# A flamingo block on one core: key weights on SyncE's queue, moved weight links, and a last group that takes its last six chunks by row halves

## The chip, the cores and the metric

The kernel runs on one core of a Trainium2 chip. The core's engines run side by side, each through its own list of instructions in order: TensorE (PE, with its weight loads PEld), VectorE (DVE), ScalarE (ACT), GpSimd (POOL), and SyncE (SP), which here only issues transfers. They wait for one another by semaphores. The metric is the device time of one execution in microseconds (us), as the median of several runs; lower is better.

## The reference

`x` is (8, 100, 128) and the context (8, 1444, 64). For every batch element:

```
h   = layernorm(x)
q   = h @ Wq          (16 heads of 64)
k,v = ctx @ Wk, ctx @ Wv
att = softmax(q k^T / 8) v
x   = x + tanh(g0) * (att @ Wo + bo)
h   = layernorm(x)
g,u = fp4(h) @ fp4(w_gate)^T, fp4(h) @ fp4(w_up)^T
x   = x + tanh(g1) * fp4(silu(g) * u) @ fp4(w_down)^T
```

`fp4` rounds every block of 16 numbers to the eight magnitudes 0, 0.5, 1, 1.5, 2, 3, 4, 6 times a scale of the block.

## The kernel before

**Tiling.** A group is one batch element and eight of its sixteen heads, so there are 16 groups (0 to 15). Its 800 rows are 8 heads by 100 queries. Keys are multiplied into the queries (`A` is Wq times Wk, `q` is A times the transposed input `xT`), values into the output weights (`vo`). A group's 1444 keys are twelve chunks of 120 or 121. A group has 24 slots; in a slot PE makes the scores of one chunk for one half of the rows (400 columns, halves k = 0 and 1) in one of two score banks, with two products (L874, L875), and ACT takes their exponential into `probs` (L715). Score slot s waits for the exponential of slot s - 2 (L863). `probs` has six buffers.

**Attn blocks.** `attn_pair` (L877) multiplies two chunks of `probs` with the context, for one row half, into `attn`; twelve such blocks make a group, `PV_SLOTS` says behind which slot each stands. `pv_done` counts them.

**Row sums.** The softmax's denominators are sums over the chunks. DVE adds some chunks into `acc_v` (L1044), POOL the others into `acc_p` (L562); `add_last` joins the two. PE then sums over the keys of a chunk (`sum`, L810), and `proj` (L817) multiplies `attn_sb`, ACT's copy of `attn` (L697), with `vo`. ACT scales each head by its reciprocal sum and POOL adds the heads. This work on a group is done in the slots of the next group; for the last group it is done after the last slot, by `finish`, where DVE scales and adds the heads itself (`last_heads`).

**Row maxima.** The shift of a group's scores comes from maxima of products that PE makes for the next group during this one (`max`, L803; 21 of them) and that DVE reduces (L1022). `max_tiles` (L1055) joins them, PE turns the result (`shift`, L806), and DVE writes it beside the low part of the queries (`q_ls`). All of PE's smaller products go through a ring of four PSUM banks, in the order of `ring_keys`; a product waits until the one four places earlier has been read.

**Start and finish.** The start loads weights on the queues of SP and ACT, makes A, q and the first twelve maxima, and puts products of constants without use (`keep_warm`, L847) between them to keep PE busy; the same is done twice in `finish`. After the head sums `finish` does layer norm, the nine links of `fp4`, the gate, up and down products and the store, one after the other.

**Weights.** The three FFN weights are rounded to fp4 on the chip in nine links, at the slots of groups 0 to 2 that `W_LINK_SLOTS` names for DVE and, for links 3 and 7, at the chunks that `W_POOL_AT` names for POOL; PE transposes them (`wT`) in group 2.

## Time and profile before

| what | value |
|---|---|
| time, three runs | 558.51 us median (556.88 to 558.65) |
| profiled execution | 559.11 us, its span 557.3 us |
| mean granted clock of TensorE | 0.986 of full speed |
| busy, share of the span | PE 97%, DVE 78%, ACT 56%, POOL 51% |
| span of the slots, group 0's first score to the last | 27 to 530 us |

The span is from the first to the last instruction. A busy PE is not a PE at its peak, since matmuls are pipelined and their ends modelled. A row of the timeline has its start, its length, engine and line, and in brackets how long the engine had stood idle and what ended that. PE runs a product in fp32 as two records, so that a count of records there is twice that of the products.

### The profile page before, as it was taken

The page shows a single profiled execution, that of the slowest core. Times are in us where ns is not written, and L with a number is a line of the kernel's source. Part 1 is how long each engine was busy: PE and PEld are TensorE (multiplying, and loading weights), DVE is VectorE, ACT ScalarE, POOL GpSimd, SP SyncE. Part 2 cuts the span into 40 slices and gives each one's busy share as a digit, 9 for nine tenths or more (in the row PEclk, how much of TensorE's full clock was granted, in tenths as well). Part 3 has the DMA queues.
Part 4 walks back from the last instruction along what each step waited for, and adds up shares of the span by engine and source line. Part 5 has one row for each costly group of instructions (what it writes and reads, how often), then busy time and mean ns, then how long its engine had stood idle before and what let it go on. Part 6 is the DMA issues. An engine that isn't in the chain of part 4 may idle for free.

```text
span 557.3 us, 8219 instructions
## 1 busy us (share of the span) xinstructions
PE 538.3 (97%) x2765; PEld 322.3 (58%) x2765; DVE 436.3 (78%) x752; ACT 313.2 (56%) x723; POOL 286.2 (51%) x264
## 2 busy tenths in 40 slices
PE   6989899989999999999999999999999999999985
PEld 3555565646556565646556565756556565745542
DVE  3668778888786978889796988789796988777665
ACT  4166545665567645675567654675567654545511
POOL 3109077483726566294726566294726566193800
PEclk8999899999999999999999999999999999999997
DMA  8402000120001100120010200120000100000000
GB/s 199 93 2 54 1 1 1 31 54 2 0 28 30 32 1 1 36 53 1 2 29 22 38 1 2 32 56 2 0 28 5 28 1 1 5 0 1 2 4 4
DMA packets 10017, 12.28 MB, mean 22 GB/s; under 512 B 4144, under 2 KB 7736, under 8 KB 9976
## 3 DMA queue, kind: packets, MB, share of 16 engines
q1 hardware_dynamic: 8728, 8.79, 6.4%
q0 software_dynamic: 560, 2.59, 3.0%
q10 hardware_dynamic: 688, 0.39, 0.3%
q8 instruction: 22, 0.36, 0.3%
q14 instruction: 19, 0.16, 0.1%
HBM read 11.35 MB, written 0.41 MB: 21 GB/s over the span
## 4 chain that ended last, share of the span: by engine, by line
PE 90%; DVE 5%; issue 1%; ACT 1%; DMA 1%; ACTq 0%; POOL 0%; DVEq 0%
PE attn L891 28%; PE scores L874 19%; PE ring L803 13%; PE scores L875 12%; PE ring L817 5%; PE ring L810 4%; PE ring L783 3%; DVE max L1022 2%; PE ring L823 2%; PE attn L847 1%; PE ring L831 1%; PE ring L806 1%; DMA wkT<-in_WkT 1%; PE ring L827 0%; DVE acc_v L1044 0%
## 5 line engine op out<-in xcount | busy, mean ns | idle before, releaser
L715 ACT ACTIVATE probs<-scores 120x400 f32<-120x400 f32 (+1 forms) x384 | 185.4, 505 | 159.8 <-PE scores L875 157.4
L1022 DVE TENSOR_REDUCE max<-ring 116x1 f32<-116x482 f32 (+2 forms) x336 | 203.8, 652 | 65.0 <-PE ring L803 63.5
L562 POOL TENSOR_TENSOR acc_p<-acc_p,probs 120x800 f32<-120x800 f32 x79 | 153.2, 1939 | 66.7 <-ACT probs L715 61.6
L891 PE MATMUL attn<-probs,ctx_n 120*64 120x400 f32 (+1 forms) x768 | 171.6, 526 | 0.2 <-ACT probs L715 0.2
L874 PE MATMUL scores<-q_hh,k_hl 128*120 128x400 f32 (+1 forms) x384 | 154.8, 403 | 0.8 <-DVE q_ls L1026 0.7
L874 PEld LDWEIGHTS scores<-q_hh,k_hl 128*120 128x120 f32 (+1 forms) x384 | 69.9, 182 | 126.7 <-ACT probs L715 90.8
L875 PE MATMUL scores<-q_ls,k_h 71*120 71x400 f32 (+1 forms) x384 | 133.3, 347 | 0.0
L803 PE MATMUL ring<-k_hl,q_hh 128*116 128x482 f32 (+2 forms) x336 | 113.2, 407 | 1.3 <-ACT q_hh L608 0.8
L875 PEld LDWEIGHTS scores<-q_ls,k_h 71*120 71x120 f32 (+1 forms) x384 | 70.6, 184 | 4.0 <-issue 0.2
L891 PEld LDWEIGHTS attn<-probs,ctx_n 120*64 120x64 f32 (+1 forms) x768 | 38.0, 134 | 52.7 <-issue 32.7
L803 PEld LDWEIGHTS ring<-k_hl,q_hh 128*116 128x116 f32 (+1 forms) x336 | 58.9, 179 | 11.9 <-DVE max L1022 3.0
L631 ACT ACTIVATE head_out<-ring,rsum 100x128 f32<-100x128 f32 x120 | 37.6, 367 | 30.7 <-PE ring L817 29.0
L1044 DVE TENSOR_TENSOR acc_v<-acc_v,probs 120x800 f32<-120x800 f32 x48 | 48.9, 1019 | 4.8 <-ACT probs L715 4.1
L501 POOL TENSOR_TENSOR stats<-stats,eps 100x1 f32<-100x1 f32 x16 | 3.0, 189 | 86.5 <-DVE stats L984 86.5
L521 POOL TENSOR_TENSOR head_out<-head_out 100x512 f32<-100x512 f32 (+2 forms) x45 | 43.4, 965 | 2.4
L562 POOL TENSOR_TENSOR acc_p<-probs 121x800 f32<-121x800 f32 x16 | 30.1, 1884 | 19.3 <-ACT probs L715 19.3
L608 ACT ACTIVATE q_hh<-ring 64x400 fp32r<-64x400 f32 x64 | 31.9, 498 | 10.7 <-PE ring L783 9.5
L817 PE MATMUL ring<-vo,attn_sb 128*100 128x128 f32 x256 | 33.3, 273 | 0.0
L817 PEld LDWEIGHTS ring<-vo,attn_sb 128*100 128x100 f32 x256 | 30.7, 166 | 1.6 <-issue 0.7
L413 POOL TENSOR_TENSOR e_gate<-e_gate,ones 100x352 f32<-100x352 f32 x7 | 6.7, 962 | 47.8 <-ACT gate L664 47.8
L1004 DVE TENSOR_TENSOR q_ls<-ring,q_hh 64x400 fp32r<-64x400 f32 x32 | 18.3, 571 | 9.0 <-ACT q_hh L608 8.2
L810 PEld LDWEIGHTS ring<-ones,acc_v 121*100 121x100 f32 x256 | 25.0, 168 | 0.4
(128 smaller groups left out, 478.1 us busy)
## 6 DMA issues: line engine op xcount, KB each, us to landing
ctx_n<-in_ctx SPq DMA_DIRECT2D x8, 360.0 KB
ctxT<-in_ctxT SPq DMA_DIRECT2D x7, 361.0 KB, 4.0
k_hl<-in_ctxT POOLq DMA_DIRECT2D x7, 361.0 KB, 4.8
wvT<-in_WvT SPq DMA_DIRECT2D x2, 256.0 KB, 5.4
wo<-in_L_xattn_Wo SPq DMA_DIRECT2D x1, 512.0 KB, 6.6
x_in<-in_x SPq DMA_DIRECT2D x8, 50.0 KB
out<-y_out SPq DMA_DIRECT2D x8, 50.0 KB
ctxT<-in_ctxT SPq DMA_DIRECT2D x2, 180.5 KB, 4.5
```

The costliest lines, as they stand in the source:

```text
L521: pool.tensor_tensor(head_out[0:N, 0:n, :], head_out[0:N, 0:n, :], head_out[0:N, n:2 * n, :], ALU.add).then_inc(head_done, 1)
L562: pool.tensor_tensor(acc_p[0:r, t.g % 2, :], left, probs[0:r, c % PROBS, :], ALU.add).then_inc(sum_p, 1)
L631: op = act.activation(head_out[0:N, h, :], ring[0:N, bank, i * D:(i + 1) * D], ACT.Copy, scale=rsum[0:N, h:h + 1])
L715: act.activation(probs[0:r, c % PROBS, k * HALF:(k + 1) * HALF], scores[0:r, slot % SCORE_BANKS, 0:HALF], ACT.Exp).then_inc(probs_full, 1)
L803: mm = pe.matmul(dst[0:rows, 0:b - a], q_hh[:, (t.g + 1) % 2, tile * TROWS:tile * TROWS + rows], k_hl[par][:, a:b], start=True, stop=True)
L810: mm = pe.matmul(dst[0:N, h:h + 1], acc_v[0:CROWS[0], (t.g + 1) % 2, h * N:(h + 1) * N], ones[0:CROWS[0], 0:1], start=True, stop=True)
L817: mm = pe.matmul(dst[0:N, i * D:(i + 1) * D], attn_sb[:, h * N:(h + 1) * N], vo[:, HG * ((t.g + 1) % 2) + 2 * i + k, :], start=True, stop= ...
L874: pe.matmul(dst, k_hl[par][:, a:a + r], q_hh[:, half, cols], start=True, stop=False)
L875: pe.matmul(dst, k_h1[par][0:C + TILES, a:a + r], q_ls[0:C + TILES, half, cols], start=False, stop=True).then_inc(scores_full, 1)
L891: mm = pe.matmul(attn[64 * i:64 * i + C, k, 0:HALF], ctx_n[0:r, par, c, :], probs[0:r, c % PROBS, k * HALF:(k + 1) * HALF], start=(j == 0) ...
L1022: dve.tensor_reduce(max3[0:rows, tile, part:part + 1], src[0:rows, 0:MAXC[part + 1] - MAXC[part]], AX.X, ALU.max).then_inc(free, 1)
L1044: dve.tensor_tensor(acc_v[0:r, t.g % 2, :], left, probs[0:r, c % PROBS, :], ALU.add).then_inc(sum_v, 1)
```

## The change

1. At the start, the transfer of one half of the key weights moves from ACT's queue, where it was the second of three, to SP's, behind the first input.
2. `keep_warm` gets a width; at the start its products have 256 columns instead of 512, and there are two instead of three ahead of the fourth maximum. In `finish` there are seven and eight instead of six and six.
3. The maxima of group 0 (`FIRST_MAX_SLOTS`), the weight links and the weight transposes get other slots.
4. In the last group chunks 6 to 11 are taken first all for row half 0 (slots 12 to 17) and then all for half 1 (18 to 23). The attn blocks stand two by two, and those of half 0 come ahead of half 1. DVE joins the sums of chunks 0 to 5 in slot 13 and adds the other six chunks by halves; POOL adds only chunks 1 and 2. The row sums, the projection and the first four heads of half 0 are done inside the group (slots 20 to 23), the rest in `finish`.
5. In `finish` the gate's exponential and the add behind it are done by halves, and the last link of `fp4` in parts of 256 and 96.

The diff's core:

```
-LAST_SUM_V, LAST_SUM_P = [0, 3, 6, 9, 10, 11], [1, 2, 4, 5, 7, 8]
+LAST = GROUPS - 1
+LAST_SUM_V, LAST_SUM_P = [0, 3, 4, 5], [1, 2]
+HALVED = CHUNKS // 2
+LAST_ADDS = [6, 7, 8, 9, 10, 11]
+LAST_JOIN_SLOT = 13
...
-LAST_FFN_SLOTS = {**FFN_SLOTS, 19: ('hT', 0), 20: ('hT', 1), 22: ('down', 0)}
-W_SLOTS = {(2, slot): ('wT', i) for i, slot in enumerate((5, 13, 16, 17, 18, 21))}
+LAST_FFN_SLOTS = {**FFN_SLOTS, 20: ('hT', 0), 21: ('hT', 1), 22: ('down', 0)}
+W_SLOTS = {(2, 3): ('wT', 0), (2, 14): ('wT', 1), (2, 15): ('wT', 2), (2, 16): ('wT', 3), (2, 19): ('wT', 4), (2, 20): ('wT', 5)}
...
-WARM = [2, 6, 6]
-START_WARM = {('max', 0): 2, ('max', 1): 3, ('shift', 0): 0, ('late', 0): 0, ('score', 0): 2}
...
+LAST_ADD_SLOTS = {14: (6, 0), 15: (7, 0), 16: (8, 0), 17: (9, 0), 18: (10, 0), 19: (11, 0), 20: (6, 1), 21: (7, 1), 22: (8, 1), 23: (9, 1)}
+LAST_PV_SLOTS = [5, 5, 9, 9, 13, 13, 17, 17, 19, 22, 23, 24]
+LAST_POST_SLOTS = {21: ("lsum", 0), 22: ("lproj", 0)}
+LAST_COPY_SLOT, LAST_HEADS_SLOT = 20, 23
+WARM = [2, 7, 8]
+START_WARM = {('max', 0): 2, ('max', 1): 2, ('shift', 0): 0, ('late', 0): 0, ('score', 0): 2}
...
-FIRST_MAX_SLOTS = {7: 1, 8: 2, 10: 1, 11: 3, 12: 2, 13: 2, 14: 2, 16: 2, 18: 3, 20: 3}
+FIRST_MAX_SLOTS = {8: 3, 9: 2, 10: 3, 12: 2, 13: 1, 14: 2, 15: 2, 18: 5, 19: 1}
...
-W_LINK_SLOTS = {(0, 22): 0, (1, 3): 1, (1, 5): 2, (1, 7): 4, (1, 15): 5, (1, 23): 6, (2, 0): 8}
-W_POOL_AT = {(1, 1): 3, (1, 11): 7}
+W_LINK_SLOTS = {(0, 22): 0, (1, 2): 1, (1, 6): 2, (1, 7): 4, (1, 8): 5, (1, 13): 6, (1, 21): 8}
+W_POOL_AT = {(1, 4): 3, (1, 6): 7}
...
-FINISH = [("proj", 0), ("sum", 0), ("proj", 1), ("zT", 0), ("gate", 0), ("up", 0), ("hT", 0), ("hT", 1), ("down", 0)]
+FINISH = [("sum", 1), ("proj", 1), ("zT", 0), ("gate", 0), ("up", 0), ("hT", 0), ("hT", 1), ("down", 0)]
...
+    if g == LAST and slot >= 2 * HALVED:
+        return HALVED + slot % HALVED, slot // HALVED - 2
...
+    if g == LAST and c >= HALVED:
+        return (1 + k) * HALVED + c + 1
...
+def pv_order(g):
+
+    blocks = [(j, k) for j in range(CHUNKS // 2) for k in range(2)]
+    if g == LAST:
+        return blocks[:HALVED] + sorted(blocks[HALVED:], key=lambda block: block[1])
+    return blocks
...
+        def last_add(c, k):
+            done = LAST_ADDS.index(c) if c != "all" else len(LAST_ADDS)
+            return Turn(LAST).count(ADDS_V, len(LAST_SUM_V) + len(LAST_ADDS) * k + done)
...
+            sp.dma_start(wkT[0:C, 0:4, 0, :], WkT[0:C, 0:4, :]).then_inc(qk_in[0], 16)
...
-                    act.activation(e_gate[0:N, :], src[0:N, 0:F], ACT.Exp, scale=-1.0)
+                    if t.g == GROUPS:
+                        for half in range(2):
+                            cols = slice(half * F // 2, (half + 1) * F // 2)
+                            act.activation(e_gate[0:N, cols], src[0:N, cols], ACT.Exp, scale=-1.0).then_inc(last_exp, 1)
+                    else:
+                        act.activation(e_gate[0:N, :], src[0:N, 0:F], ACT.Exp, scale=-1.0)
...
-            act.dma_start(wkT[0:C, 0:4, 0, :], WkT[0:C, 0:4, :]).then_inc(qk_in[0], 16)
...
-                act.wait_ge(pv_done, t.count(12, k - 1))
+                act.wait_ge(pv_done, t.count(12, -3 * (1 - k) if t.g == GROUPS else k - 1))
...
+                    if t.g == LAST and slot == LAST_COPY_SLOT:
+                        copy_attn(Turn(GROUPS), 0)
...
-                    pe.wait_ge(sum_v, own_adds(t, 0) + 1)
-                    for h in range(HG):
+                    if t.g == GROUPS:
+                        pe.wait_ge(sum_v, last_add("all", k))
+                    else:
+                        pe.wait_ge(sum_v, own_adds(t, 0) + 1)
+                    for h in range(HG) if t.g < GROUPS else range(4 * k, 4 * k + 4):
...
-            def keep_warm(times, dst):
+            def keep_warm(times, dst, n=512):
 
                 for _ in range(times):
-                    pe.matmul(dst, ident[:, :], ones[:, 0:1].to_broadcast([128, 512]), start=True, stop=True)
+                    pe.matmul(dst[:, 0:n], ident[:, :], ones[:, 0:1].to_broadcast([128, n]), start=True, stop=True)
...
-                keep_warm(START_WARM.get(key, 0), attn[:, 0, :])
+                keep_warm(START_WARM.get(key, 0), attn[:, 0, :], 256)
...
-                return PV_SLOTS if g else FIRST_PV_SLOTS
+                return LAST_PV_SLOTS if g == LAST else PV_SLOTS if g else FIRST_PV_SLOTS
...
+            def last_heads(k):
+                t = Turn(GROUPS)
                 par = t.parity(-1)
+                at = [(Turn(LAST), ("lproj", 0)), (t, ("proj", 1))][k]
+                bank, n = at[0].ring(at[1])
+                wait_reads(dve, [(Turn(LAST), ("lsum", 0)), (t, ("sum", 1))][k])
+                if k == 0:
+                    dve.wait_ge(head_done, Turn(LAST).count(4, 0))
+                dve.wait_ge(ring_full[bank], n)
                 for i in range(4):
+                    h, chain = 4 * k + i, i % 2
+                    if h == 5:
+                        first_bank, first_n = Turn(LAST).ring(("lproj", 0))
+                        dve.wait_ge(ring_free[first_bank], first_n)
+                    elif h == 7:
+                        dve.wait_ge(last_done[1], 2)
+                    elif h >= 2:
+                        dve.wait_ge(last_done[chain], h // 2)
+                    part = ring[0:N, bank, i * D:(i + 1) * D]
+                    if h == 1:
+                        op = dve.tensor_scalar(head_out[0:N, 0, :], part, rsum[0:N, h:h + 1], None, ALU.mult)
+                    else:
+                        total = (y[0:N, par, :], head_out[0:N, 0, :])[chain]
+                        op = dve.scalar_tensor_tensor(out=total, in0=part, scalar=rsum[0:N, h:h + 1], in1=total, op0=ALU.mult, op1=ALU.add)
+                    op.then_inc(ring_free[bank] if i == 3 else last_done[chain], 1)
+                if k == 1:
+                    dve.wait_ge(last_done[0], 4)
+                    wait_reads(dve, at)
+                    dve.tensor_tensor(y[0:N, par, :], y[0:N, par, :], head_out[0:N, 0, :], ALU.add).then_inc(head_done, 4)
...
+            def add_half(c, k):
+                r, cols = CROWS[c], slice(k * HALF, (k + 1) * HALF)
+                dve.wait_ge(probs_full, Turn(LAST).count(SLOTS, scored(LAST, c, k)))
+                dve.wait_ge(sum_v, last_add(c, k))
+                dve.tensor_tensor(acc_v[0:r, LAST % 2, cols], acc_v[0:r, LAST % 2, cols], probs[0:r, c % PROBS, cols], ALU.add).then_inc(sum_v, 1)
...
+                    if t.g == LAST and slot in LAST_ADD_SLOTS:
+                        add_half(*LAST_ADD_SLOTS[slot])
+                    if t.g == LAST and slot == LAST_JOIN_SLOT:
+                        add_last(Turn(GROUPS))
+                    if t.g == LAST and slot == LAST_HEADS_SLOT:
+                        last_heads(0)
...
-                add_last(t, 1)
-                dve.wait_ge(probs_full, t.count(SLOTS, 0))
-                dve.wait_ge(sum_v, own_adds(t, 0))
-                dve.tensor_tensor(acc_v[0:CROWS[-1], 1, :], acc_v[0:CROWS[-1], 1, :], probs[0:CROWS[-1], (CHUNKS - 1) % PROBS, :], ALU.add).then_inc(sum_v, 1)
+                for c in (10, 11):
+                    add_half(c, 1)
...
-                        swiglu(dve, t, 0)
-                        dve.wait_ge(hid_done, 3 * t.batch() - 2)
+                        for half in range(2):
+                            cols = slice(half * F // 2, (half + 1) * F // 2)
+                            dve.wait_ge(last_exp, half + 1)
+                            dve.tensor_tensor(e_gate[0:N, cols], e_gate[0:N, cols], ones[0:N, 0:1].to_broadcast([N, F // 2]), ALU.add).then_inc((last_one, hid_done)[half], 1)
+                        dve.wait_ge(last_one, 1)
                         sigmoid(t, 0)
                         sigmoid(t, 1)
                         swiglu(dve, t, 2)
-                        for link in range(LINKS):
+                        for link in range(LINKS - 1):
                             h_fp4_link(t, link)
+                        dve.wait_ge(hq4, LINKS * t.batch() - 1)
+                        for a, b in ((0, 256), (256, F)):
+                            n = (b - a) // BLOCK
+                            wide = f_small[0:N, 0, a // BLOCK:b // BLOCK].rearrange("p (n o) -> p n o", o=1).to_broadcast([N, n, BLOCK])
+                            mag, dst = [w[0:N, a:b].rearrange("p (n k) -> p n k", k=BLOCK) for w in (f_abs, h_fp4)]
+                            dve.tensor_tensor(dst, mag, wide, ALU.mult).then_inc(hq4, 1)
```

In the start, PE's rows of before from the q products (`xT,a_all`) to the fourth maximum (`k_hl,q_hh`); `ones,ident` are the keep-warm products:

```order
L783 MATMUL ring<-xT,a_all 128x100 x4
L847 MATMUL attn<-ones,ident 128x512 x2
L803 MATMUL ring<-k_hl,q_hh 116x482 x3
L841 MATMUL attn<-wkT,wqT 128x128 x4
L847 MATMUL attn<-ones,ident 128x512 x3
L803 MATMUL ring<-k_hl,q_hh 116x482 x3
```

The same of the change:

```order
L820 MATMUL ring<-xT,a_all 128x100 x4
L887 MATMUL attn<-ones,ident 128x256 x2
L840 MATMUL ring<-k_hl,q_hh 116x482 x3
L881 MATMUL attn<-wkT,wqT 128x128 x4
L887 MATMUL attn<-ones,ident 128x256 x2
L840 MATMUL ring<-k_hl,q_hh 116x482 x3
```

The batch ahead of the first maximum and the one ahead of the fourth got half as wide, and the second also shorter.

DVE in group 1, from the group's first own add to the join of the maxima; the rows with `w_` are the weight links. Before:

```order
L1044 TENSOR_TENSOR acc_v<-probs 121x800
L1022 TENSOR_REDUCE max<-ring 116x1 x8
L1022 TENSOR_REDUCE max<-ring 104x1
L395 TENSOR_SCALAR w_t<-w_t 128x1120
L1022 TENSOR_REDUCE max<-ring 104x1 x2
L1055 TENSOR_REDUCE maxes<-max 116x7
L1026 TENSOR_TENSOR q_ls<-shift_mask,ring 7x812
L1044 TENSOR_TENSOR acc_v<-acc_v,probs 120x800 x2
L397 SCALAR_TENSOR_TENSOR w_abs<-w_abs,w_t 128x1120
```

Of the change, from link 5 (the second `w_t`) to the same place:

```order
L424 TENSOR_SCALAR w_t<-w_t 128x1120
L1071 TENSOR_REDUCE max<-ring 116x1
L1094 TENSOR_TENSOR acc_v<-probs 121x800
L1071 TENSOR_REDUCE max<-ring 116x1 x3
L426 SCALAR_TENSOR_TENSOR w_abs<-w_abs,w_t 128x1120
L1071 TENSOR_REDUCE max<-ring 116x1 x5
L1071 TENSOR_REDUCE max<-ring 104x1 x3
L1112 TENSOR_REDUCE maxes<-max 116x7
```

Link 6 (`w_abs<-w_abs,w_t`) stood behind the group's maxima and its two adds, and now stands among the maxima; link 5 moved from the last maxima to ahead of the first own add.

PE in the last group, from slot 21 to the keep-warm products; `probs,ctx_n` are attn blocks (two products each), `ones,acc_v` the row sums, `vo,attn_sb` the projections, `downT,hT` and `ident,h_fp` the FFN of the batch element before. Before:

```order
L891 MATMUL attn<-probs,ctx_n 64x400 x2
L874 MATMUL scores<-q_hh,k_hl 120x400
L875 MATMUL scores<-q_ls,k_h 120x400
L831 MATMUL ring<-downT,hT 100x128 x3
L891 MATMUL attn<-probs,ctx_n 64x400 x2
L874 MATMUL scores<-q_hh,k_hl 120x400
L875 MATMUL scores<-q_ls,k_h 120x400
L891 MATMUL attn<-probs,ctx_n 64x400 x4
L817 MATMUL ring<-vo,attn_sb 100x128 x4
L810 MATMUL ring<-ones,acc_v 100x1 x8
L817 MATMUL ring<-vo,attn_sb 100x128 x4
```

Of the change, from slot 21 (its scores stand in the row ahead) on:

```order
L867 MATMUL ring<-ident,h_fp 96x100
L850 MATMUL ring<-ones,acc_v 100x1 x4
L914 MATMUL scores<-q_hh,k_hl 120x400
L915 MATMUL scores<-q_ls,k_h 120x400
L871 MATMUL ring<-downT,hT 100x128 x3
L857 MATMUL ring<-vo,attn_sb 100x128 x4
L931 MATMUL attn<-probs,ctx_n 64x400 x2
L914 MATMUL scores<-q_hh,k_hl 120x400
L915 MATMUL scores<-q_ls,k_h 120x400
L931 MATMUL attn<-probs,ctx_n 64x400 x4
L850 MATMUL ring<-ones,acc_v 100x1 x4
L857 MATMUL ring<-vo,attn_sb 100x128 x4
```

Half of the row sums and one projection moved in front of slots 22 and 23, and behind the last score stand two attn blocks, four row sums and one projection.

## Rows read from the trace of the kernel before

**Rows 1.** The page: the chain that ended last, share of the span by engine

```profile
PE 90%; DVE 5%; issue 1%; ACT 1%; DMA 1%; ACTq 0%; POOL 0%; DVEq 0%
```

**Rows 2.** Chain in order of time, start of the kernel: start us, us, what

```profile
1.91 5.27 DMA wkT<-in_WkT
...
11.33 3.46 PE attn L847 x4
...
16.82 2.59 PE attn L847 x6
...
19.66 5.20 DVE max L1022 x9
...
25.62 1.92 PE attn L847 x4
```

**Rows 3.** Timeline, start: start us, us, engine line op out<-in xcount [idle before]

```profile
1.18 0.70 ACTq L674 DMA_DIRECT2D wkT<-in_WkT  x1
...
11.37 1.01 ACT L608 ACTIVATE q_hh<-ring 64x400 fp32r<-64x400 f32 x2 [4.05 <-PE ring L783]
...
15.23 1.79 DVE L1022 TENSOR_REDUCE max<-ring 116x1 f32<-116x482 f32 x3 [3.73 <-PE ring L803]
...
16.94 1.15 DVE L1004 TENSOR_TENSOR q_ls<-ring,q_hh 64x400 fp32r<-64x400 f32 x2
```

**Rows 4.** Windows: stretch, us, busy by engine (PE to POOL), clock, DMA share, GB/s

```profile
9.30:11.30 2.00, 1.97 (x9) 2.00 (x10) 1.97 (x3) 0.00 (x0) 0.00 (x0) 0.50 1.08 253
...
14.80:16.00 1.20, 1.20 (x6) 0.98 (x6) 0.77 (x2) 0.00 (x0) 0.66 (x2) 0.62 1.17 299
...
60.00:64.00 4.00, 4.00 (x16) 2.75 (x15) 2.73 (x3) 1.48 (x3) 0.00 (x0) 0.57 0.01 4
```

**Rows 5.** Timeline of POOL, DVE and PE in group 0

```profile
42.21 1.89 POOL L562 TENSOR_TENSOR acc_p<-probs 121x800 f32<-121x800 f32 x1 [6.94 <-ACT probs L715]
...
42.55 2.40 DVE L1044 TENSOR_TENSOR acc_v<-probs 121x800 f32<-121x800 f32 x1 [0.28 <-ACT probs L715]
...
55.98 1.79 DVE L1022 TENSOR_REDUCE max<-ring 104x1 f32<-104x482 f32 x3 [0.63 <-PE ring L803]
...
58.19 0.36 PE L806 MATMUL ring<-ident,maxes 116*7 116x116 f32 x2 [1.45 <-DVE maxes L1055]
...
59.87 1.42 PE L891 MATMUL attn<-probs,ctx_n 120*64 120x400 f32 x4
```

**Rows 6.** Timeline of DVE in group 1: maxima, and weight link 6

```profile
84.47 2.36 DVE L1022 TENSOR_REDUCE max<-ring 116x1 f32<-116x482 f32 x4 [0.59 <-PE ring L803]
...
93.32 1.32 DVE L397 SCALAR_TENSOR_TENSOR w_abs<-w_abs,w_t 128x1120 f32<-128x1120 f32 x1
```

**Rows 7.** Timeline of PE and DVE, last group and the head sums behind it

```profile
520.47 0.89 PE L891 MATMUL attn<-probs,ctx_n 120*64 120x400 f32 x4
...
522.22 0.89 PE L891 MATMUL attn<-probs,ctx_n 120*64 120x400 f32 x4
...
530.00 1.56 PE L891 MATMUL attn<-probs,ctx_n 120*64 120x400 f32 x8
...
531.29 0.99 DVE L1135 TENSOR_TENSOR acc_v<-acc_v,probs 120x800 f32<-120x800 f32 x1
...
532.51 1.49 PE L810 MATMUL ring<-ones,acc_v 121*100 121x1 f32 x16
...
533.86 1.10 PE L817 MATMUL ring<-vo,attn_sb 128*100 128x128 f32 x8
...
537.03 0.29 DVE L969 TENSOR_TENSOR y<-y,head_out 100x128 f32<-100x128 f32 x1
```

**Rows 8.** Timeline of DVE and PE in the finish

```profile
544.29 0.53 DVE L413 TENSOR_TENSOR e_gate<-e_gate,ones 100x352 f32<-100x352 f32 x1 [2.55 <-ACT gate L664]
...
552.14 0.73 PE L827 MATMUL ring<-ident,h_fp 100*128 100x100 f32 x3 [2.98 <-DVE h_fp L401]
...
553.36 1.57 PE L831 MATMUL ring<-downT,hT 128*100 128x128 f32 x6 [0.49 <-ACT hT L671]
```

More of the change, by code:

```diff
@@ L734, in finish @@
             def finish(t):
-                copy_attn(t, 0)
                 copy_attn(t, 1)
@@ L1009, in ring_use @@
                 kind, k = key
-                if kind not in ("A", "max", "first", "shift", "late", "sum", "down"):
+                if kind not in ("A", "max", "first", "shift", "late", "sum", "lsum", "down"):
                     return
```

47 lines of the change are left out of this document (18 added, 29 removed).

## The prediction, made before the change was run

> **What bounds the kernel now.** I read the page first: its chain of work that ended last is TensorE (PE) for 90% and VectorE (DVE) for 5% [rows 1]. So almost everything that PE does counts, and time can be won only where PE does work that nobody needs, where it waits, or where its clock is low. I then read the chain in order of time for the start [rows 2], the timeline around it [rows 3] and the granted clock by stretches [rows 4], the end of group 0 [rows 5], group 1 for the moved weight links [rows 6], and the last group with its finish [rows 7, 8]. The profiled execution took 559.11 us, of which 557.3 are the span; the median of the three runs is 558.51. I make the sum against 559.11 and take the difference off the median. About 0.3% (1.7 us) is what a measurement here can tell from no change.
>
> **The start.** The chain goes: the last piece of wkT lands at 1.91 + 5.27 = 7.18, the A and q products, four keep-warm records of 3.46 us, three maxima, the second A products, then 2.59 us of keep-warm, nine DVE maxima of 5.20 in all, and 1.92 of keep-warm ahead of the first score [rows 2].
>
> *The DMA.* wkT's second piece was the third transfer on ACT's queue and was issued at 1.91, behind one issued at 1.18 that took 0.70 to issue [rows 2, 3]. Now the other piece goes second on SP, and this one takes the 1.18 place: 0.73 earlier. The first A product waits for all three transfers, so I take 0.7; bounds 0 (landing set by the DMA engines, not by the issue) and 0.7. The same insertion puts ctxT and every later load of SP one issue later, some 0.7 by the issue of that size [rows 3]; copy_k has work to spare, since q's copies begin only after the q products, at 11.37 [rows 3].
> The Trainium skill, "DMA: Bandwidth & Descriptors", section "Issuing engines are not separate DMA queues", says that transfers issued from several engines run on the same 16 DMA engines, so that a second queue saves only the sequencer's issue time. The DMA share, 1.08 still in the stretch from 9.3 to 11.3 [rows 4], is that of full engines, so by that rule the gain could be 0 and the sum below 0.7 smaller; this is a rival.
>
> *The keep-warm products.* They go from 512 to 256 columns, and from three to two ahead of the fourth maximum. The first batch falls from 3.46 to 1.73. q's copies end at 11.37 + 1.01 = 12.38 [rows 3], with 0.7 off 11.7, before the shorter batch ends (11.33 - 0.7 + 1.73 = 12.4), so nothing else takes its place: the first DVE maximum starts 2.4 earlier, at 12.8 instead of 15.23. From there DVE has three maxima (1.79) and split_q (1.15) [rows 3] before the fourth maximum's bank is free: 12.8 + 1.79 + 1.15 = 15.7. On PE the second A products and one third of the 2.59 (0.86) must also fit. Here the clock matters: the level is 1.2 GHz from 9.3 on (0.50) and rises to 2.4 GHz inside 14.8 to 16.0 (mean 0.62, so near 15.7) [rows 4], after PE had been busy without a gap since the q products. If it rises as late again, the maxima and A products run at half speed and PE gets to the fourth maximum near 17.0; if earlier, DVE's 15.7 decides. Before, that point was 16.82 + 2.59 less some overlap, 18.8. So 1.9 to 3.1 from both edits; I take 2.5. The nine maxima behind it are DVE's pace and move as they are. The last batch, 1.92, halves, and the chain has this batch there and not DVE's shift [rows 2], so 0.9 more. Start: 3.4, with bounds 2.4 (A no earlier, late rise) and 4.0.
>
> **Group 0.** PE waited 1.45 at 58.19 for DVE's maxima, and the level then fell: attn rows of 1.42 instead of 0.89, mean clock 0.57 in 60 to 64 [rows 4, 5, 7]. The new table lets the last six maxima go in slots 18 and 19 instead of 18 and 20, so that DVE's gap of 0.63 ahead of 55.98 closes. The first DVE add also moves behind five maxima; before, it took 2.40, since POOL's add from 42.21 to 44.10 held it; 0.99 is its usual time [rows 5, 7], and maxima queued behind it filled the four ring banks. With two more maxima done ahead of it PE should be held some 0.3 less. Gain on the wait: 0.63 + 0.3 = 0.9, leaving about 0.5. If the wait is that short I expect that the level holds. A mean of 0.57 over four us, with PE busy throughout [rows 4], is 4 x (1 - 0.57) = 1.7 us of full-speed work lost. Bounds 0.8 (level falls anyway) and 3.2 (no wait, no fall); I take 2.6.
>
> **Groups 1 and 2, the weight links.** All links stay; they move. Link 6, 1.32 [rows 6], goes from the end of group 1, where DVE has no maxima, to slot 13, between them. There DVE had a gap of 0.59 before a run of four maxima [rows 6], and the four ring banks then fill, so PE waits: 1.32 - 0.59 = 0.7, and more if POOL holds the two-input operation as in rows 5. Link 5 leaves the same stretch, but only after those maxima. I take a loss of 1.0; bounds 0 and 2.0. The transposes of the weights are the same in number and shape and PE pays them in any slot: 0.
>
> **The last group.** Two edits pull against each other.
> *Inside.* Row sums and projection of the first half (half of 1.49, and 1.10 less overlap, about 1.6 together [rows 7]) now stand between the scores. PE has no free time there, so they delay the last block by 1.6. Doubling attn blocks saves: two slots with one block take 522.22 - 520.47 = 1.75; the pair behind the last score takes 1.56 where two alone take 2 x 0.89 [rows 7]. That is about 0.25 for each of four doubles, 1.0. But four scores in a row outrun ACT: a score bank is free again only when the exponential two slots back is done, which I put at 0.3 for each of two runs of four, 0.6 (an estimate without a row of its own; 0 to 1.2). And ACT's attn copy and hT copies stand ahead of slot 22: 0.4, guessed alike. The last block ends about 1.6 later, near 533.2 instead of 531.56.
> *Behind it.* Before, from 531.56 to the last head sum at 537.03: 5.5. Now only one half-width add (0.6), half the row sums (0.75), one projection (1.0) and four head operations remain: about 3.1 from the last block. So 533.2 + 3.1 = 536.3, a gain of 0.7. DVE must add twelve half chunks, each with a wait on the one before, at about 0.6 (half of 0.99 and the overhead): 7.2, where POOL's three adds are gone. If DVE is late, PE's first row sums wait: bounds -1.0 and 1.6.
>
> **The finish.** The gate's add started at 544.29 behind exp and gate copy [rows 8]; it now waits for its own half exp only, two adds follow one another, and the reciprocals start about 0.4 earlier. The split of the last h link gives hT's first part 0.1. hT and down ran at the low level (0.73 and 1.57) after PE had been idle for 2.98 [rows 8]; two more keep-warm products and the shorter DVE chain leave about 1.0 idle (a product is two records, and four records took 3.46 at the low level [rows 2], so 0.87 a product at the high one), and I expect the level to hold: half of 2.3, about 0.9 on the path. Last group and finish: 0.7 + 0.4 + 0.1 + 0.9 = 2.1; bounds -0.7 and 3.0.
>
> **Sum.** 3.4 + 2.6 - 1.0 + 2.1 = 7.1. 559.11 - 7.1 = 552.0, and from the median 558.51 - 7.1 = **551.4 us**. All least bounds together give 2.4 + 0.8 - 2.0 - 0.7 = 0.5 (558.0), all best 4.0 + 3.2 + 3.0 = 10.2 (548.3).
>
> **Rivals.**
> 1. *DVE becomes the bound of the last group* (0.20). Twelve adds in a chain, the h links and POOL's head sums, which hold a DVE operation with two inputs as in rows 5: PE waits for the first row sums and the group loses 1.0 instead of gaining 0.7; nothing else differs, 553.1. For it: DVE's order puts seven half adds and the last two h links into slots 14 to 20. Against: POOL's three adds leave.
> 2. *The level falls all the same* in group 0 and at the end (0.15): 1.7 + 0.9 back, 554.0. For it: some wait is left in both places. Against: the wait is about a third of what it was.
> 3. *The DMA saves nothing* (0.10): 0.7 back, 552.1.
> 4. *Slower* (0.05): the shorter keep-warm products leave PE idle enough that it is still at 1.2 GHz when group 0 scores. From 15.7 to 27.5 PE was nearly always busy at the high level [rows 2, 4]; at half speed this costs up to 10, against 7.1 gained: about 561. It decides if the rise comes so much later than 15.7 that more than 8.8 us is lost (7.1 and the 1.7 of the measurement). Against: PE's work stays gapless from the q products to the third batch.
> 5. *No change* (0.04): gains of the start are taken back by a wait that is fixed in time, such as a load. Against: no wait of PE for a DMA is left behind 7.2 in the chain.
>
> **How the numbers follow.** The forecast has 0.46, with 550 to 553 for itself. Low end of the range: the forecast with the better bounds of the start, of group 0 and of the finish, 0.6 + 0.6 + 0.9 less, 549.3, taken to 549.0. High end: rivals 1 and 2 together with a loss of 2.0 in group 1, 551.4 + 1.7 + 2.6 + 1.0 = 556.7, taken in to 556.0 since all three together are unlikely. Rivals 1 to 3 are all faster by over 1.7 (below 556.8); with a little off for rivals joined, faster 0.88, within 0.3% 0.07, slower 0.05.
>
> **What would show it.** Start: A's first product near 6.5, the first max near 12.8, the first score about 3.4 earlier. Group 0: wait before the shift product under 0.9 and a clock of 1.00 throughout. Group 1: a new wait of PE for maxima near slot 15. Last group: the last block about 1.6 later in its group, the last head sum 0.7 earlier. Finish: clock 1.00 until the last product. A level that stays low at the start, or first row sums that wait for DVE, would make it wrong.

## The result, and the profile after

| | before | change |
|---|---|---|
| time, median of ten runs | 557.08 us | 547.99 us |
| profiled execution | 559.11 us | 548.18 us |
| its span | 557.3 us | 546.4 us |
| mean granted clock | 0.986 | 1.000 |

The ratio is 0.9843, with a 95% interval of 0.9812 to 0.9873: faster by 1.6%. The forecast was 551.4 with a range of 549.0 to 556.0, so the sign was right and the size too small: 547.99 lies below even the 548.3 to which all its best bounds add up. Executions of one kernel differ by several us, since the level of TensorE's clock falls in other places each time, and the ratios leave out those over 1.5% above the fastest of their kernel (the 567.6 here, and one of e7 below at 1144.8 with a mean clock of 0.454). The ten runs of before reach from 555.3 to 559.2 with one at 567.6; nine of the change lie from 546.9 to 548.7 and one, with a mean clock of 0.987, at 553.6.

I compare the two profiled executions at points that both programs have. The last column is what the prediction's terms add up to there.

| point | before | after | earlier by | predicted |
|---|---|---|---|---|
| A's first product | 7.22 | 5.47 | 1.75 | 0.7 |
| first DVE maximum | 15.23 | 11.10 | 4.13 | 2.4 |
| first score | 26.97 | 21.33 | 5.64 | 3.4 |
| shift product, group 0 | 58.19 | 51.18 | 7.01 | 4.3 |
| shift product, group 1 | 89.31 | 81.27 | 8.04 | 5.0 |
| shift product, group 2 | 122.34 | 113.83 | 8.51 | 5.0 |
| shift product, group 14 | 499.60 | 491.11 | 8.49 | 5.0 |
| last add of the head sums | 537.03 | 527.69 | 9.34 | 5.7 |
| gate's add | 544.29 | 534.46 | 9.83 | 6.1 |
| end of the span | 557.3 | 546.4 | 10.9 | 7.1 |

Of the 3.8 that the prediction lacked, 2.2 come at the start, 0.5 by group 0's shift product, 0.8 in groups 1 and 2, where the weight links were to cost 1.0, and 0.3 at the end. Groups 3 to 14 changed by 0.02.

The chain of after, start of the kernel (start us, us, what; the counterpart of [rows 2]):

```profile
1.75 3.75 PE attn L887 x4
```

It begins with PE's warm products; the transfer is no longer in it. The timeline of the same stretch of after (L881 is A, L820 the q products, L887 keep-warm, L914 the scores; the counterpart of [rows 3]):

```profile
1.18 0.70 ACTq L709 DMA_DIRECT2D wkT<-in_WkT  x1
1.21 0.69 SPq L462 DMA_DIRECT2D wkT<-in_WkT  x1
1.95 0.86 SPq L463 DMA_DIRECT2D ctxT<-in_ctxT  x1
5.47 1.96 PE L881 MATMUL ring<-wkT,wqT 128*128 128x128 f32 x8
8.38 1.11 PE L820 MATMUL ring<-xT,a_all 128*128 128x100 f32 x8 [0.95 <-DVE a_all L1067]
9.32 1.06 PE L887 MATMUL attn<-ones,ident 128*128 128x256 f32 x4
11.10 1.79 DVE L1071 TENSOR_REDUCE max<-ring 116x1 f32<-116x482 f32 x3 [0.56 <-PE ring L840]
14.01 3.96 PE L840 MATMUL ring<-k_hl,q_hh 128*116 128x482 f32 x9 [0.74 <-DVE q_ls L1053]
21.33 0.41 PE L914 MATMUL scores<-q_hh,k_hl 128*121 128x400 f32 x1
```

A begins as the warm products end at 5.5. A, the q products and the first score of before:

```profile
7.22 1.16 PE L841 MATMUL ring<-wkT,wqT 128*128 128x128 f32 x8 [1.58 <-DMA wkT<-in_WkT]
9.33 2.00 PE L783 MATMUL ring<-xT,a_all 128*128 128x100 f32 x8 [0.95 <-DVE a_all L1018]
26.97 0.74 PE L874 MATMUL scores<-q_hh,k_hl 128*121 128x400 f32 x1
```

The lengths of the products tell the level. In before A took 1.16, at the high level, and the q products behind it 2.00: the level had risen and fell again. In after A took 1.96, so the level was still low, but the q products took 1.11: it had risen by then and stayed. A's lead of 1.75 is therefore 0.95 at the q products, and what comes on top behind them is due to the level and the shorter keep-warm products. The windows of after (columns as in [rows 4]) show it high there and in group 0:

```profile
9.30:11.30 2.00, 1.79 (x9) 1.25 (x9) 1.44 (x3) 1.73 (x4) 0.63 (x1) 1.00 0.98 245
60.00:64.00 4.00, 4.00 (x30) 2.65 (x27) 3.16 (x7) 1.16 (x3) 1.88 (x1) 1.00 0.00 0
```

The shift products of groups 0, 1 and 2 of after: the wait of 1.45 in group 0 [rows 5] is gone, and one of 1.28 stays in group 2.

```profile
51.18 0.36 PE L843 MATMUL ring<-ident,maxes 116*7 116x116 f32 x2
81.27 0.36 PE L843 MATMUL ring<-ident,maxes 116*7 116x116 f32 x2
113.83 0.36 PE L843 MATMUL ring<-ident,maxes 116*7 116x116 f32 x2 [1.28 <-DVE maxes L1112]
```

The end of after (the counterpart of [rows 7, 8]): last attn blocks, row sums, the last add, the gate's adds, hT and down.

```profile
522.83 1.56 PE L931 MATMUL attn<-probs,ctx_n 120*64 120x400 f32 x8
524.54 0.84 PE L850 MATMUL ring<-ones,acc_v 121*100 121x1 f32 x8
527.69 0.29 DVE L1018 TENSOR_TENSOR y<-y,head_out 100x128 f32<-100x128 f32 x1
534.46 0.59 DVE L1212 TENSOR_TENSOR e_gate<-e_gate,ones 100x176 f32<-100x176 f32 x2 [2.05 <-ACT e_gate L696]
542.09 0.45 PE L867 MATMUL ring<-ident,h_fp 100*128 100x100 f32 x3 [0.53 <-DVE h_fp L1224]
543.11 0.87 PE L871 MATMUL ring<-downT,hT 128*100 128x128 f32 x6 [0.57 <-ACT hT L706]
```

The last block ends at 524.39 instead of 531.56, so it lost 8.49 - 7.17 = 1.3 inside the group, and the work behind it is 2.2 shorter. hT and down run at the high level (0.45 and 0.87 against 0.73 and 1.57).

### The profile page after: what moved, and what is told of

Read it like the earlier page. It is cut to its first block, busy times and chain, and to the rows that moved or that the text cites. A ratio compares the mean times of both kernels' runs of the same rounds, so it can differ in the third digit from the quotient of the medians.

```text
span 546.4 us, 8243 instructions
## 1 busy us (share of the span) xinstructions
PE 532.9 (98%) x2769; PEld 320.1 (59%) x2769; DVE 439.4 (80%) x765; ACT 313.1 (57%) x724; POOL 280.0 (51%) x260
## 4 chain that ended last, share of the span: by engine, by line
PE 90%; DVE 7%; issue 2%; ACT 1%; POOL 0%; DVEq 0%; ACTq 0%; POOLq 0%
PE attn L931 28%; PE scores L914 19%; PE ring L840 13%; PE scores L915 12%; PE ring L857 5%; PE ring L850 4%; DVE max L1071 3%; PE ring L820 3%; PE ring L863 2%; PE ring L871 1%; PE ring L843 1%; PE attn L887 1%; ACT q_hh L638 1%; DVE e_gate L1025 0%; PE ring L799 0%
## 5 line engine op out<-in xcount | busy, mean ns | idle before, releaser
L592 POOL TENSOR_TENSOR acc_p<-acc_p,probs 120x800 f32<-120x800 f32 x75 | 145.2, 1936 | 64.1 <-ACT probs L749 59.8
L914 PE MATMUL scores<-q_hh,k_hl 128*120 128x400 f32 (+1 forms) x384 | 154.6, 402 | 1.2 <-DVE q_ls L1075 0.7
L914 PEld LDWEIGHTS scores<-q_hh,k_hl 128*120 128x120 f32 (+1 forms) x384 | 69.6, 181 | 125.1 <-ACT probs L749 89.5
L840 PE MATMUL ring<-k_hl,q_hh 128*116 128x482 f32 (+2 forms) x336 | 111.9, 403 | 1.9 <-DVE q_ls L1053 0.7
L1094 DVE TENSOR_TENSOR acc_v<-acc_v,probs 120x800 f32<-120x800 f32 x47 | 47.8, 1018 | 1.7 <-ACT probs L749 1.1
L850 PE MATMUL ring<-ones,acc_v 121*100 121x1 f32 x256 | 24.0, 223 | 0.1
```

Source lines behind the costliest of these rows:

```text
L592: pool.tensor_tensor(acc_p[0:r, t.g % 2, :], left, probs[0:r, c % PROBS, :], ALU.add).then_inc(sum_p, 1)
L840: mm = pe.matmul(dst[0:rows, 0:b - a], q_hh[:, (t.g + 1) % 2, tile * TROWS:tile * TROWS + rows], k_hl[par][:, a:b], start=True, stop=True)
L850: mm = pe.matmul(dst[0:N, h:h + 1], acc_v[0:CROWS[0], (t.g + 1) % 2, h * N:(h + 1) * N], ones[0:CROWS[0], 0:1], start=True, stop=True)
L914: pe.matmul(dst, k_hl[par][:, a:a + r], q_hh[:, half, cols], start=True, stop=False)
L1094: dve.tensor_tensor(acc_v[0:r, t.g % 2, :], left, probs[0:r, c % PROBS, :], ALU.add).then_inc(sum_v, 1)
```

## The experiments

"The landing" below is the theory that the transfer's new place, and the idle time of PE ahead of A that goes with it, give the part of the start that the forecast lacked.

**The start, one edit at a time.** e1 is before with only the transfer moved, e2 before with only the shorter keep-warm products, e3 and e4 are the change without the one and without the other.

```diff
 # e1 (before); e3 takes the same edit back from the change
+sp.dma_start(wkT[0:C, 0:4, 0, :], WkT[0:C, 0:4, :]).then_inc(qk_in[0], 16)
-act.dma_start(wkT[0:C, 0:4, 0, :], WkT[0:C, 0:4, :]).then_inc(qk_in[0], 16)
 # e2 (before); e4 takes the same edits back from the change
-START_WARM = {('max', 0): 2, ('max', 1): 3, ...
+START_WARM = {('max', 0): 2, ('max', 1): 2, ...
+                keep_warm(START_WARM.get(key, 0), attn[:, 0, :], 256)
```

> The kernel before with one edit: the half of the key weights goes on SyncE's queue. Theory (the landing): the transfer issued in second place lands near 5.3 us instead of 7.2, A begins near 5.5, right behind the first warm products, and as PE no longer idles 1.6 us there, its clock stays at 2.4 GHz until the first score. The q products then take 1.1 instead of 2.0 and the keep-warm batch 1.9 instead of 3.7; the first score comes 3.0 to 3.5 us earlier, and the time falls by 2.5 to 3.5 us. Rival (the keep-warm products): only the 0.7 us of the issue are won, the level falls to 1.2 GHz near 9.3 as before, and the time falls by at most 1 us.

> The kernel before with the start's keep-warm products cut to 256 columns and the second batch to two, nothing else. Theory (the landing): A still begins at 7.2, the level still falls near 9.3, so the first score comes only 2 to 2.7 us earlier, which is what the prediction had for these edits without the transfer. Rival (the keep-warm products): the shorter batch by itself brings the clock back earlier, the first score comes 4.5 us or more earlier and the time falls by 4 us or more.

> The change with the transfer put back on ACT's queue. Theory (the landing): A begins 1.7 later, the level falls near 9.3 and the first score comes 2.5 to 3.5 us later than in the change; time 550.5 to 551.5. Rival (the keep-warm products): 0.7 us later, about 548.7, with the clock at 2.4 GHz throughout.

> The change with the keep-warm products of the start as before (512 columns, three in the second batch). Theory (the landing): the level stays at 2.4 GHz also with the wide products, and only their own columns come back: about 0.6 us in the first batch, 1.7 in the second and 0.8 in the third, 2 to 3 us, time 550 to 551. Rival (the keep-warm products): the level falls again near 9.3, and 4 us or more are lost, time 552 or more.

e1: 553.59 against 557.29, ratio 0.9927 (0.9899 to 0.9954): one transfer is worth 3.7 us by the medians and 4.1 by the ratio. Its timeline (L841 A, L783 the q products, L874 the scores):

```profile
5.46 1.48 PE L841 MATMUL ring<-wkT,wqT 128*128 128x128 f32 x8
7.90 1.11 PE L783 MATMUL ring<-xT,a_all 128*128 128x100 f32 x8 [0.95 <-DVE a_all L1018]
22.45 0.74 PE L874 MATMUL scores<-q_hh,k_hl 128*121 128x400 f32 x1
```

The first score comes 4.5 earlier than in before, more than expected, and the rival's 1 us is out. e2: 556.36, ratio 0.9986 (0.9951 to 1.0021): no difference that can be told, although its profiled execution, the fastest of its twelve (552.38), had the first score 4.1 earlier (22.86), which neither theory had said. e3: 552.03, ratio 0.9885 (0.9837 to 0.9932), 4 us above the change by the medians, in runs that scatter from 548.4 to 555.2. Its profiled execution is the fastest of these six:

```profile
6.54 1.16 PE L881 MATMUL ring<-wkT,wqT 128*128 128x128 f32 x8 [1.35 <-DMA wkT<-in_WkT]
8.65 1.11 PE L820 MATMUL ring<-xT,a_all 128*128 128x100 f32 x8 [0.95 <-DVE a_all L1067]
```

A waited for the transfer, and the q products still took 1.11; the first score was only 0.26 later than in the change. So the landing by itself costs little where the level holds. e4: 551.58, ratio 0.9875 (0.9826 to 0.9925), by the ratios 2 us above the change; first score at 22.94, 1.6 later than in the change, with A at 1.96 and the q products at 1.11 as there. The wide products thus cost 1.6 and not the level, as the landing theory said (it had 2 to 3); this execution, at 554.7, also has a fall in group 2 (below).

**Other executions of before, and the idle time.** e5 is before unedited. e9 is before with a third warm product ahead of A, e10 the change with only one.

> The kernel before, unedited, in another execution. Theory (the falls are not fixed to the program): every wait has the length that it had, 1.45 us ahead of the shift product of group 0 and 1.58 in group 2, but the low level of TensorE's clock shows in other places than in the execution on which the prediction rests, or in fewer; the stretch from the shift product of group 0 to that of group 1 takes 29.5 us if there is no fall and 31.1 if there is, and the start reaches the first score near 24 us without a fall and near 27 with one. Rival (the falls follow the waits): the level falls near 9 us and near 59 us again, the first score comes at 27.0, and the stretch takes 31.1.

```diff
-WARM = [2, 6, 6]
+WARM = [3, 6, 6]      # e9, on before
-WARM = [2, 7, 8]
+WARM = [1, 7, 8]      # e10, on the change
```

> The kernel before with three instead of two warm products ahead of A (WARM of 3, 6, 6), so that PE has hardly any idle time before the key weights land; the transfer is issued as before. Theory (the idle time ahead of A decides the level): A's products take 1.1 to 1.5 and the q products 1.1 instead of 2.0, the first score comes near 24 us (22.45 of the transfer alone, plus 1.3 to 1.7 for the later landing) instead of 25.1 to 27.0, and the time falls by 1.5 to 3 us. Rival (only the landing counts): the q products take 2.0 as before in at least part of A and q, and the first score stays at 25 to 27.

> The change with one instead of two warm products ahead of A (WARM of 1, 7, 8), so that PE is idle again before A although the key weights land early. Theory (the idle time ahead of A decides the level): A still begins at 5.5, but the q products and the first keep-warm batch run at half speed (2.0 and 1.7 to 2.0), and the first score comes 2 us or more later than in the change, near 23.5; time 550 or more. Rival (only the landing counts): first score 21 to 21.5 and the time of the change, 548.

The timeline of e5: A, the q products, and the shift products of groups 0 and 1.

```profile
6.38 2.08 PE L841 MATMUL ring<-wkT,wqT 128*128 128x128 f32 x8 [0.71 <-DMA wkT<-in_WkT]
9.41 2.00 PE L783 MATMUL ring<-xT,a_all 128*128 128x100 f32 x8 [0.95 <-DVE a_all L1018]
58.59 0.36 PE L806 MATMUL ring<-ident,maxes 116*7 116x116 f32 x2 [1.45 <-DVE maxes L1055]
88.12 0.36 PE L806 MATMUL ring<-ident,maxes 116*7 116x116 f32 x2
```

A and the q products in e9:

```profile
7.24 1.16 PE L841 MATMUL ring<-wkT,wqT 128*128 128x128 f32 x8 [0.93 <-DMA wkT<-in_WkT]
9.35 1.11 PE L783 MATMUL ring<-xT,a_all 128*128 128x100 f32 x8 [0.95 <-DVE a_all L1018]
```

The same in e10:

```profile
4.72 2.06 PE L881 MATMUL ring<-wkT,wqT 128*128 128x128 f32 x8
7.74 2.00 PE L820 MATMUL ring<-xT,a_all 128*128 128x100 f32 x8 [0.95 <-DVE a_all L1067]
```

e5 (558.05): the start is slow again, with the first score at 26.46, but in another way: A too took 2.08, so the level had not risen yet, where in before it had risen and fell. Behind the same wait of 1.45 the stretch to group 1's shift product takes 29.53 instead of 31.12: the fall of [rows 4, 5] was that of one execution. Instead e5 lost 0.9 to a fall earlier in group 0, as e9 did: from the shift product before this one (34.68) it took 23.9, and 23.0 in before. The landing theory was half right on the other two. e9's profiled execution keeps the level with A as late as 7.24, and its first score comes at 23.90, as expected; its median (556.22, ratio 0.9993, 0.9965 to 1.0020) shows no gain, so the expected 1.5 to 3 us failed. e10: 549.6, hardly further from the change than a repeat of it (e15 below, 549.38); A began earlier, at 4.72, but ran at half speed, and so did the q products; the first score came at 22.15, 0.8 later than in the change and less than expected.

Over all profiled executions: with the transfer on SyncE's queue and two warm products the q products took 1.10 to 1.11 in eight of eight, in e9 and e11 too; with the transfer on ACT's queue they took 2.00 three times (before, and e5 and e7, where A was at the low level too), 1.57 and 1.40 (e2, e8), and once 1.11 (e3). But e9, which keeps the level, has 0.93 us of idle time ahead of A, and e5, which has no high level there, 0.71: the length of the gap alone does not decide. That the work ahead of it counts as well is likely (e10 has half the warm products and no such idle time) but rests on one execution each; how the two share is open. The Trainium skill, "TensorE: Matmul & The Clock Gate", section "What's actually happening", says that where the first change of level falls varies between runs of the same kernel; these executions agree: in the six whose start is that of the change (after, e6, e12 to e15) A took 1.08 to 2.08.

**Why the transfer lands earlier.** e11 holds SyncE's context transfers until A's weights are in.

```diff
             load_x(0, 0)
+            sp.wait_ge(qk_in[0], 48)
             sp.dma_start(ctxT[:, 0:KC[1]], ctxT_in[0, :, 0:KC[1]]).then_inc(first_ctx, 16)
```

> The kernel before, with SyncE's queue held behind its first input until all three transfers of the first A weights have landed, so that the context's two transfers do not run beside them. The last of the three is issued at 1.9 on ACT's queue, as before. What is read is the landing of that transfer and the start of A, not the time, since the context then comes late. Theory (the landing is set by the bytes that are queued ahead on the shared DMA engines): it lands near 5.5, 1 to 1.7 earlier than in the kernel before, as in the change. Rival (it is set by the issue and the transfer's own length): it lands between 6.4 and 7.2, as in the executions of before.

Its timeline: the issue of the third transfer, the context's first issue, and A (L842).

```profile
1.90 0.63 ACTq L676 DMA_DIRECT2D wkT<-in_WkT  x1
4.24 0.52 SPq L434 DMA_DIRECT2D ctxT<-in_ctxT  x1
5.47 1.71 PE L842 MATMUL ring<-wkT,wqT 128*128 128x128 f32 x8
```

SyncE goes on at 4.24, so the transfer issued at 1.90 took at most 2.34, where it took 5.27 in before [rows 2] and 4.4 to 5.3 in the other executions with that queue order. It was not slow; it ran beside the context's bytes, which were issued ahead of it. The piece issued at 1.18, beside them too, landed 4.9 after its issue in before and 2.9 in the change. As e11 also holds the later loads of SyncE's queue, the context's share is not shown apart from theirs. The landing is earlier than the theory had (5.5). A starts at 5.47, when the warm products end, as in the change.

**The weight links.** e6 is the change with W_SLOTS, W_LINK_SLOTS and W_POOL_AT of before.

> The change with the weight links and transposes in the slots of before. The prediction's step (links cost 1.0): the time falls by about 1 us, to 547. Rival, from the traces (group 1 loses 0.55 and group 2 wins 0.47 back): the shift product of group 1 comes 0.5 earlier, that of group 2 at the same time as in the change within 0.2, and the time is that of the change within 0.5 us, 547.5 to 548.5.

547.9, that of the change. Shift products of groups 0 to 2:

```profile
50.75 0.36 PE L843 MATMUL ring<-ident,maxes 116*7 116x116 f32 x2
80.28 0.36 PE L843 MATMUL ring<-ident,maxes 116*7 116x116 f32 x2
113.31 0.36 PE L843 MATMUL ring<-ident,maxes 116*7 116x116 f32 x2 [1.58 <-DVE maxes L1112]
```

Group 0 to 1 takes 29.53 here and 30.09 in the change: the loss of the moved links is 0.56. It arises at one maximum product, at 76.57 in the change, that waits for DVE's maxima, as forecast. Group 1 to 2 takes 33.03 and 32.56: 0.47 comes back. The prediction had priced one stretch of the move and not the one that the links left.

**Group 0's maxima, and the end, alone.** e7 is before with the new FIRST_MAX_SLOTS; e8 is the last group and finish of the change on the rest of before.

> The kernel before with the new slots of group 0's maxima, nothing else. The prediction's step: the wait of 1.45 ahead of the shift product falls to about 0.5, and with it the level holds there in every execution: the time falls by 1 to 2.6 us. Rival: the wait is gone altogether, which is worth 1.0 us (the distance from the early shift product to this one, 23.0 before and 21.95 in the change), and the clock's part is a matter of the execution: median 555.8 to 556.6.

> The last group and the finish of the change on the rest of before (transfer, keep-warm products of the start, first maxima and links as before). The prediction's step: the last head sum 0.7 earlier, the finish 1.4 of which 0.9 is the clock: median about 555. Rival: the structural part is 1.5 (0.85 in the group, 0.6 in the gate and hT), and the clock's 0.9 is won only in executions in which the kernel before falls there: the distance from the last group's shift product to the end falls from 57.7 to 55.3 against an execution with that fall, and from 56.9 against one without.

e7: 559.09, ratio 1.0025 (0.9997 to 1.0053), against both expectations. From the earlier shift product in group 0 to the one in the table it takes 21.95 instead of 23.0, so the 1.0 is won there. In the profiled execution a fall in group 2 took more than that back (34.5 to the next shift product instead of 31.4); where the other runs lost it is not shown, but the eleven in the ratio have mean clocks of 0.978 to 0.987. e8: 554.43, ratio 0.9949 (0.9923 to 0.9975), near the 555 of the prediction's step; from the last shift product to the end it takes 55.2, as the change does (55.3), against 57.7 in before. With the old finish the down products were at the low level in six of seven profiled executions (before, e1, e5, e7, e9, e11); in e2 they were not, and the stretch took 56.8.

By the ratios, the four parts tried alone on before (e1, e2, e7, e8) give 4.1 + 0.8 - 1.4 + 2.8 = 6.3 us of the change's 8.7, and the links give nothing (e6). The rest is not assigned; it lies within the intervals, which reach 1.5 to 2 us to either side for each part.

**The last warm products.** e13 is the change with WARM of 2, 6, 6.

> The change with six and six warm products in the finish, as before, instead of seven and eight. The prediction's step (the added products and the shorter chain keep PE's idle time near 1.0 and so the level): with six, PE is idle 2.2 us ahead of hT, the level falls as in four of five executions of kernels with the old finish, hT and down take 0.73 and 1.57 instead of 0.45 and 0.87, and the time rises by 0.9 to 549. Rival (the shorter chain is enough): hT and down keep 0.45 and 0.87 and the time stays within 0.3 of the change.

Its hT and down products:

```profile
540.71 0.73 PE L867 MATMUL ring<-ident,h_fp 100*128 100x100 f32 x3 [2.26 <-DVE h_fp L1224]
541.93 1.57 PE L871 MATMUL ring<-downT,hT 128*100 128x128 f32 x6 [0.49 <-ACT hT L706]
```

PE is idle for 2.26, the level falls, and the stretch from the last shift product takes 56.1 instead of 55.3: 0.8 of the predicted 0.9 hang on the three added products. The median of six, 548.01, does not show it; the 0.8 rests on this one execution, whose start was 1.2 faster than that of the profiled change.

**A wait that is left.** In group 2, and with 0.80 in group 14, PE waits for the maxima's join, ahead of which DVE has an operation of z's second fp4 link that took 0.17 in the finish, where POOL adds nothing, and 2.48 here, beside POOL's adds. The timeline of after:

```profile
111.12 2.48 DVE L416 TENSOR_SCALAR f_small<-f_small 100x8 f32<-100x8 f32 x1
111.39 4.20 POOL L592 TENSOR_TENSOR acc_p<-acc_p,probs 120x800 f32<-120x800 f32 x2
```

Three kernels are the change with other slots for these links (Z_SLOTS; the change has 16, 18, 19, 19, 20, ...):

```diff
+Z_SLOTS = [16, 19, 19, 19, 20, 21, 22, 22, 22]   # e12
+Z_SLOTS = [16, 20, 20, 20, 20, 21, 22, 22, 22]   # e14
+Z_SLOTS = [16, 17, 19, 19, 20, 21, 22, 22, 22]   # e15
```

> The change with one more edit: the second link of z's fp4 moves from slot 18 to slot 19 of the even groups, behind the join of the maxima, so that its short DVE operation (0.2 us, but 2.5 where POOL's add runs beside it) no longer stands ahead of the join. Theory: PE's waits of 1.28 ahead of the shift product of group 2 and of 0.80 in group 14 go away, 2 us, time 546, and with the wait of group 2 goes the place in which the level fell in three of the executions so far. Rival (DVE is late anyway): the join waits for the next thing in DVE's order, at most 0.5 us is won, time 547.5 to 548.

> The change with the second to fourth z link in slot 20 of the even groups, where they stand behind DVE's write of the shift. Theory (the second link, held by POOL's add, delays the join of the maxima): PE's waits of 1.28 in group 2 and 0.80 in group 14 go away and nothing else is held: 2 us, 546. Rival (DVE's work is only put off): the z links then come late for PE's zT in the next group, or DVE's adds for the row sums, and the time is 548 or more.

> The change with the second z link in slot 17, ahead of the last two maxima of the even groups. Theory (only the long hold of over 2 us matters): there POOL's earlier add ends about 0.7 us after the link's place, so the hold is 0.7 and the join comes about 1.3 earlier in group 2; the other even groups lose up to 0.2 each, in all 547 to 548. Rival: the hold moves the maxima themselves, whose banks PE then waits for, and the time is 549 or more.

e12: 560.19, 12 us slower than the change by the medians, and 15 in the profiled executions. The join came in time, but now the held operations stood ahead of the write of the shift, which began 3.3 behind the shift product instead of 2.0. DVE in group 2 of e12:

```profile
114.31 1.86 DVE L420 TENSOR_TENSOR f_abs<-z,f_small 100x128 f32<-100x128 f32 x1
116.21 1.00 DVE L1075 TENSOR_TENSOR q_ls<-shift_mask,ring 7x812 fp32r<-7x812 f32 x1
```

PE's waits in e12 (us in all, times, longest):

```profile
PE scores L914 <- DVE q_ls L1075: 8.6, 8, 1.4
```

Most of the rest are falls of the level (mean clock 0.984). e14: 547.94, no better: group 2 gains 1.3 and group 14 0.9, but the distance to each shift product of the six odd groups 3 to 13 grows by 0.3. e15 turned out to leave every engine's order as in the change, so it tests nothing and is a repeat of it: 549.38 (547.1 to 553.9), which shows how far six runs can lie from ten. Here too the wait of 1.27 was followed by a fall (32.9 instead of 31.4 to the next shift product). No version here beats the change.

## Why the prediction was right in sign and wrong in size

**The start, 3.4: the step that failed is "The DMA".** It put the landing earlier by the shift of the issue, "bounds 0 ... and 0.7", and the sum behind it left the clock as it was ("the level is 1.2 GHz from 9.3 on"). Both missed. A came 1.75 earlier. The bound was wrong because the transfer's 5.27 was taken as its own length; e11 shows it to be at most 2.3, the rest coming from what ran beside it, the context's bytes foremost, ahead of which the new place puts it. The rule that I weighed, that of the Trainium skill, "DMA: Bandwidth & Descriptors", section "Issuing engines are not separate DMA queues", holds in that all transfers share the engines. From it I drew that only issue time can be saved; the measurement decides against that, since the order among shared bytes moved A by more than twice the 0.73 of the issue.

The larger miss is the level, on which the step put nothing: I looked for a later or earlier rise, not for the idle 1.58 ahead of A. As A itself ran at the low level, the q products began 0.95 earlier, against the 0.7 of the step; but then they took 0.9 less, the first DVE maximum came another 2.3 earlier and not 1.7, and the first score another 1.5 and not 1.0. Of the 2.2 that the start's sum lacked, 2.0 thus come behind A, most of it where my sum had left the q products and the first batch at half speed. With the transfer on SyncE's queue and two warm products the q products were at the high level in all eight profiled executions. The transfer is worth about 4 us in the time (e1) and not 0.7, and the shorter keep-warm products 1.6 at the first score and another 0.3 by group 0's shift product (e4), not 2.7, part of which I had worked out at the low level. The transfer's part is shown by the time; how it reaches the level is argued from single profiled executions, and e9 and e10 bear it out only in part. Where the level was high in time without the transfer (e3), the execution lost little.

**Group 0, 2.6: right in the sum, in part by luck.** The wait of 1.45 is gone (I had 0.5 left), worth 1.0. The level held, worth 31.12 - 29.54 = 1.6 against this execution. But as "I expect that the level holds" it was a claim on the wait, and behind the same 1.45 it fell in one of seven profiled executions (before, e1, e2, e5, e8, e9, e11). It is a gain against the execution that I was shown, not against the median, from which I took it off too.

**Weight links, -1.0: mis-sized.** -0.6 in group 1, by the wait that was foretold, and +0.5 in group 2, which I had at nothing: together -0.1.

**Last group, 0.7, and finish, 1.4: right.** 0.85 and 1.56. The block was 1.3 later (predicted 1.6); of the two terms guessed in it, the 0.6 for scores that outrun ACT was two waits of 0.23, and of the 0.4 for ACT's copies one wait of 0.10 shows. Gate 0.5, hT 0.2, clock at down and hT 0.85.

**The rivals.** DVE came close to bounding the last group: its half adds stand in the chain from 520.95 on, but the last of them ends with PE's last block, at 524.4, so at most the 0.15 ahead of the row sums was lost by them. "The level falls all the same", in group 0 and at the end, did not come in the profiled execution; one of the ten runs, at 553.6 with a clock of 0.987, fell somewhere, but it was not profiled. "The DMA saves nothing" is out by e1. The slower case did not come. Against the median of 557.08 the gain is 9.1, against the profiled execution 10.9, since that one had three falls (at the start, in group 0 and at the end).

## What to carry to other kernels

A landing time in a trace can hold the bytes of transfers queued ahead or beside it, so price a transfer that changes its place by what it passes on all queues, not by its issue alone. Where the clock's level can fall, count PE's idle times, ask what happens at both levels, and take a gain from a fall as one execution's until another shows it in the same place. When work moves from one stretch to another, price the stretch that it leaves too.

## What the runs showed of the hardware

The level fell behind waits of 1.27 to 1.58 in group 2 in four of fifteen profiled executions (e4, e7, e8, e15) and not in the others with the same waits; it cost 1.6 to 4.6 us. The windows of e4, stretch, us, busy by engine, clock:

```profile
113.00:115.50 2.50, 1.47 (x10) 0.85 (x6) 2.50 (x3) 1.32 (x5) 2.48 (x2) 1.00 0.54 76
117.00:124.00 7.00, 7.00 (x24) 3.95 (x22) 4.70 (x9) 1.73 (x5) 0.51 (x1) 0.50 0.00 0
```

And a granted clock of 1.00 in the first microseconds is no evidence of the high level here. In after, the first four warm records of 512 columns take 3.75 and A 1.96, in a stretch whose clock reads 1.00; records of that width take 0.46 at the high level (2.75 for six in e1). In e10 the window that holds most of the q products, at 2.00, reads 1.00:

```profile
7.30:9.30 2.00, 1.56 (x7) 1.59 (x8) 1.94 (x4) 0.00 (x0) 0.00 (x0) 1.00 1.12 254
```

At the start the products' lengths tell the level.
